# Last layer's self and cross attention of a four-layer decoder: two loops with a barrier between them, run as one

**Profile.** One profiled execution on the slowest core, in us unless ns is written; L12 is line 12 of the kernel. 1 busy time (PEld: TensorE's weight loads), 2 busy tenths in 40 slices (PEclk: granted clock), 3 DMA queues, 4 the chain that ended last, 5 costly groups with the idle time before them and its releaser, 6 DMA issues. The chain is left out here.

```text
span 1642.6 us, 25782 instructions
## 1 busy us (share of the span) xinstructions
PE 1428.1 (87%) x8360; PEld 1030.2 (63%) x8360; DVE 1096.7 (67%) x2831; ACT 796.2 (48%) x2003; POOL 752.1 (46%) x1214
## 2 busy tenths in 40 slices
PE   6999997889999988999999698556888777789999
PEld 4666764578888852333377587434666555568887
DVE  6877776357677669889845735675866588954222
ACT  3444442143434358788721624456777477741111
POOL 3888882056656646766712122434656423320000
PEclk9999997899999995555599899769999989999999
DMA  7000002100000016555450000020423264310000
GB/s 274 26 8 8 1 1 77 45 15 7 1 8 1 1 27 116 92 98 85 89 197 1 0 1 0 4 109 15 64 53 60 45 154 108 61 14 1 7 7 13
DMA packets 168836, 77.87 MB, mean 47 GB/s; under 512 B 156928, under 2 KB 161408, under 8 KB 167552
## 3 DMA queue, kind: packets, MB, share of 16 engines
q1 hardware_dynamic: 168704, 76.23, 19.9%
HBM read 37.40 MB, written 1.05 MB: 23 GB/s over the span
## 5 line engine op out<-in xcount | busy, mean ns | idle before, releaser
L101 PE MATMUL banks<-normed_t,arena_a 128*128 128x256 f32 x1120 | 257.3, 385 | 2.5 <-PEq L3667 2.5
L464 POOL TENSOR_TENSOR lut_weights<-lut_weights,arena_b 128x536 f32<-128x536 f32 x128 | 181.5, 1418 | 122.3 <-DVE arena_b L454 113.1
L101 PEld LDWEIGHTS banks<-normed_t,arena_a 128*128 128x128 f32 x1120 | 215.3, 193 | 33.0 <-issue 3.1
L596 POOL TENSOR_SCALAR work<-work,small 128x256 f32<-128x256 f32 (+1 forms) x384 | 175.1, 474 | 41.8 <-DVE small L588 41.8
L101 PE MATMUL banks<-arena_a 64*128 64x512 bf16 (+1 forms) x384 | 163.4, 545 | 16.4 <-ACT arena_a L1748 8.4
L1748 ACT ACTIVATE arena_a<-banks,work 128x1024 uint8<-128x1024 f32 x128 | 154.0, 1204 | 42.3 <-DVE work L1686 36.0
L1684 DVE TENSOR_REDUCE work<-banks 128x1 f32<-128x1024 f32 x128 | 155.4, 1214 | 19.5 <-PE banks L101 19.4
L1787 POOL TENSOR_SCALAR arena_a<-arena_a 128x1024 bf16<-128x1024 uint8 x128 | 132.3, 1045 | 55.0 <-DMA arena_a<-arena_a 54.8
L107 PE MATMUL banks<-identity,work 128*128 128x128 f32 x1000 | 139.1, 281 | 19.7 <-ACT work L541 6.2
L576 ACT ACTIVATE work<-banks,small 128x256 f32<-128x256 f32 (+1 forms) x258 | 114.8, 453 | 69.0 <-DVE small L563 55.4
L107 PEld LDWEIGHTS banks<-identity,work 128*128 128x128 f32 x1000 | 115.7, 144 | 41.9 <-issue 15.2
(11 more groups left out here) (467 smaller groups left out, 3187.7 us busy)
## 6 DMA issues: line engine op xcount, KB each, us to landing
arena_a<-in_L3f_wg SPq DMA_DIRECT2D x8, 512.0 KB, 3.9
arena_b<-in_lut_idx SPq DMA_DIRECT2D x8, 268.0 KB, 3.2
arena_b<-in_L_wqn SPq DMA_DIRECT2D x4, 512.0 KB, 10.2
arena_b<-in_L_wo SPq DMA_DIRECT2D x4, 512.0 KB, 13.0
arena_a<-in_L_wq SPq DMA_DIRECT2D x1, 2048.0 KB, 7.5
arena_a<-in_L_wo SPq DMA_DIRECT2D x1, 2048.0 KB, 12.5
arena_a<-arena_a SPq DMA_TRANSPOSE x128, 2.5
arena_b<-in_L2f_gv SPq DMA_DIRECT2D x1, 2048.0 KB, 7.9
```

What stands on the lines that cost most here:

```text
L101: ins = t.matmul(out, lhs_t, rhs, start=start and i == 0, stop=stop and i == n - 1)
L464: g.tensor_tensor(o, o, lut_t[j % 2], ALU.add).then_inc(*summed.up(c * LUT + j))
L596: ins = g.tensor_scalar(e[:, c], e[:, c], A.rl[n % 2][:, 2 * hh + i:2 * hh + i + 1], 0.0, ALU.mult, ALU.add)
```

**Starting point.**

- runs: 1650.1, 1638.38, 1649.34 us; median 1649.34 us
- profiled execution: 1643.9 us, span 1642.6 us, granted clock 0.891
- busy over the whole span: PE 87%, PEld 63%, DVE 67%, ACT 48%, POOL 46%
- last self maxima / first cross maxima: 1289.34 us / 1313.83 us into the span

**Task.**

```python
x = x + _L3_attn_ref(_layernorm(x, axis=-1), w_qkv, b_qkv, w_out, b_out)
x = x + _L3_xattn_ref(_layernorm(x, axis=-1), ctx_2048, mask_BxSxS2_ff0, wq, bq, wk, bk, wv, bv, wo, bo)
x = x + _L3_ffn_ref(_layernorm(x, axis=-1), ...)

# self: causal softmax
scores = einsum('bhql,bhkl->bhqk', q, k) / sqrt(16)
scores = where(q_ind < k_ind, -10000.0, scores)
combined = einsum('bhqk,bhkl->bhql', softmax(scores), v)
return combined @ w_out + b_out

# cross: the query and output products on rows rounded to 8-bit integers
q = _w8a8_linear(x, wq, bq);  k = cond @ wk.T + bk;  v = cond @ wv.T + bv
scores = einsum('bhnd,bhld->bhnl', q, k) * inv_sqrt_d + mask[:, None]
o = einsum('bhnl,bhld->bhnd', softmax(scores), v)
return _w8a8_linear(o, wo, bo)
```

**Change tried.** The two attentions become one stage. Each engine runs one loop from n = -33 to 48, in which iteration n does the self work of iteration n + 33 and, from n = 0, the cross work of n; the barrier is gone. The first cross scores come in the iteration two behind the last self scores. The cross part takes its exponential buffers and its transposed-probability buffers from those of the self part, with waits on the last self units in place of the barrier, and continues the ring of three score banks. The output buffers `ot` of the cross part move. The cross maxima are kept negated: the combined instruction is written with scale -1.0 and a minimum in place of a maximum, so that it leaves negated masked scores and their smallest value, and ScalarE's exponential has scale -1.0, so that L3392 and the wait before it go. The SyncE queue issues all transposes of the self part, then those of the cross part; the weights of the expert network are loaded from cross pair m = 4 on, after a wait on the last self output product and on the last quantised rows of the cross input, ahead of the transposes of that pair (before: from m = 0). That last quantising moves from n = 9 to n = 11 on VectorE.

```diff
+            self.after = turns_of.s if turns_of else None
@@ probability turns, tensor
-            if n:
-                t.wait_ge(*(yield (p_t_a if hh else p_t_v), A.s, n - 1))
+            if n or A.after:
+                t.wait_ge(*(yield (p_t_a if hh else p_t_v), *((A.s, n - 1) if n else (A.after, UNITS - 1))))
@@ probability turns, vector and scalar
+        elif A.after:
+            v.wait_ge(*(yield mixed, A.after, UNITS + n - 2))
@@ scores of the cross part
-            if free := score_bank_free(A, u, hh, empties):
-                t.wait_ge(*(yield free))
+            z = 2 * u + hh - len(SCORE_BANKS)
+            t.wait_ge(*(yield (empties, A.s, z // 2, z % 2) if z >= 0 else (exped, A.after, UNITS + z // 2, z % 2)))
...
+    cross_a.eb, cross_a.pt = [self_a.eb[k] for k in (4, 5, 0, 1)], self_a.pt
+    cross_ot = [work[:, 5120:6144], work[:, 1024:2048]]
@@ self part, tensor (vector, scalar and gpsimd likewise)
-                if n == 33:
-                    yield from cross_turned_tensor(0)
-                if n in (35, 37):
-                    yield from cross_project_tensor((n - 35) // 2)
-            yield MEET
+            if n == 31:
+                yield from cross_turned_tensor(0)
@@ self part, scalar
-                if n == 34:
+            if n == 32:
                     yield from cross_turned_scalar(0)
@@ cross part
-        FIRST = 4
+        AT = UNITS + 1
@@ added_maxima
+                else:
+                    v.wait_ge(*(yield p_in_psum, A.after, UNITS - 3 + u, hh))
+                    v.wait_ge(*(yield exped, A.after, UNITS - 2 + u, 1))
                 for i in range(TB):
-                    v.tensor_tensor_reduce(..., 1.0, -3.0e38, ALU.add, ALU.max, m[:, i:i + 1])
+                    v.tensor_tensor_reduce(..., -1.0, 3.0e38, ALU.add, ALU.min, m[:, i:i + 1])
                 masked.all(s, u, hh)
-                v.wait_ge(*masked.now())
-                v.tensor_scalar(m, m, -1.0, None, ALU.mult).then_inc(*neg_max.up(s, u, hh))
@@ exponentials
-                a.wait_ge(*(yield neg_max, s, u, hh))
+                a.wait_ge(*(yield masked, s, u, hh))
-                    ins = a.activation(e[:, c], e[:, c], ACT.Exp, bias=m[:, 2 * hh + i:2 * hh + i + 1])
+                    ins = a.activation(e[:, c], e[:, c], ACT.Exp, bias=m[:, 2 * hh + i:2 * hh + i + 1], scale=-1.0)
@@ cross tensor
-            for n in range(FIRST, LAST):
+            for n in range(-AT, LAST):
+                yield from self_scores(n + AT)
                 if 0 <= n - 4 < UNITS:
                     yield from narrow_scores_tensor(N, n - 4, masked)
+                if n + AT < SELF_LAST:
+                    yield from self_tensor(n + AT)
+                if n < 0:
+                    continue
@@ cross vector
-                if n == 9:
+                if n == 11:
                     yield from cross_integers_vector(3, nf)
@@ cross gpsimd
-                    if b == NB - 1:
-                        g.wait_ge(*(yield normed_a, s, b))
+                    g.wait_ge(*(yield normed_a, s, b))
@@ sync
             for m in range(UNITS // 2):
-                if m >= 2:
-                    yield from narrow_turns_sync(N, m)
-                load_last(m)
+                yield from narrow_turns_sync(self_n, m)
+            for m in range(UNITS // 2):
+                if m == 4:
+                    sp.wait_ge(*(yield out_made, A.after, NB - 1))
+                    sp.wait_ge(*(yield vs, s, "integers", (NB - 1) * TB - 1))
+                if m >= 4:
+                    load_last(m - 4)
+                yield from narrow_turns_sync(N, m)
```

More of the change, by code:

```diff
@@ L540, in probability_turns_scalar @@
             a.wait_ge(*(yield mixed, A.s, n - 2))
+        elif A.after:
+            a.wait_ge(*(yield mixed, A.after, UNITS + n - 2))
         a.copy(A.pt[(2 * n + 1) % 4][:, 0:c], banks[5].f[:, 0:c]).then_inc(*p_t_a.up(A.s, n))
@@ L2889, in causal_scores_tensor, with cross_score_bank @@
             on_diagonal(id_100, above[2], False, True).then_inc(*scored.up(A.s, u, hh))
+    def cross_score_bank(u, hh):
+        return score_bank(UNITS + u, hh)
     def narrow_scores_tensor(N, u, empties):
@@ L2897, in narrow_scores_tensor @@
             h = 2 * (u % 2) + hh
-            if free := score_bank_free(A, u, hh, empties):
-                t.wait_ge(*(yield free))
+            z = 2 * u + hh - len(SCORE_BANKS)
+            t.wait_ge(*(yield (empties, A.s, z // 2, z % 2) if z >= 0 else (exped, A.after, UNITS + z // 2, z % 2)))
             for i in range(TB):
-                o = score_bank(u, hh)[:, i * S:(i + 1) * S]
+                o = cross_score_bank(u, hh)[:, i * S:(i + 1) * S]
                 ins = t.matmul(o.rearrange("p (j q) -> p j q", j=TB), q5[:, i, h], k5[:, :, h], start=True, stop=True)
@@ L3160, in vector @@
[L3160 to L3217, removed]
-                if n == 34:
[L3219 to L3244, removed]
-                    g.wait_ge(*(yield normed_a, s, b))
[L3246 to L3249, removed]
-                if n in (35, 36, 37, 38):
-                    yield from cross_parts_gpsimd((n - 35) // 2, (n - 35) % 2)
-            yield MEET
@@ L3254, in sync, with tensor @@
-        def sync():
-            for m in range(UNITS // 2):
-                yield from narrow_turns_sync(N, m)
-            for m in range(2):
-                yield from narrow_turns_sync(cross_n, m)
-            yield MEET
-        return tensor, vector, scalar, gpsimd, sync
+        def tensor(n):
+            if n == 0:
+                t.wait_ge(*(yield loaded[9], "all"))
+            if 0 <= n - 8 < UNITS:
+                yield from heads_tensor_of_pair(n - 8)
+            if n < UNITS and n % 2 == 0:
+                yield from qkv_tensor(n // 2)
+            if batch_at(n) is not None:
+                yield from out_tensor(batch_at(n))
+            if n == 1:
+                yield from norm_tensor(s, nf, heads_bank, [3], by_scalar=True)
+            if n - 2 in WEIGHTS:
+                yield from cross_weights_tensor(A, WEIGHTS.index(n - 2))
+            if 0 <= n - 6 < UNITS:
+                yield from share_turns_tensor(A, n - 6)
+            if n == 31:
+                yield from cross_turned_tensor(0)
@@ new lines, in vector @@
+        def vector(n):
+            if n == 0:
+                v.wait_ge(*(yield loaded[9], "all"))
+            if 0 <= n - 7 < UNITS:
+                yield from probability_turns_vector(A, n - 7)
+            if 0 <= n - 4 < UNITS:
+                yield from maxima(n - 4)
+            if 0 <= n - 5 < UNITS:
+                yield from sums_vector(A, n - 5)
+            if 0 <= n - 1 < UNITS and n % 2 == 0:
+                yield from parts_vector(N, n // 2 - 1, 2)
+            if n < UNITS and n % 2 == 0:
+                yield from qkv_vector(n // 2)
+                v.wait_ge(*vs.now())
+                yield from parts_vector(N, n // 2, 0)
+            if n < UNITS and n % 2:
+                yield from parts_vector(N, n // 2, 1)
+            if batch_at(n) is not None:
+                yield from out_vector(batch_at(n))
+            if n in WEIGHTS:
+                yield from cross_weights_vector(WEIGHTS.index(n))
+            if n == 11:
+                b4 = W["b10"][:, 0:4 * 192].rearrange("p (g c) -> p g c", g=4)[:, :, 0:64]
+                v.wait_ge(*(yield loaded[10], "all"))
+                v.tensor_scalar(b4, b4, HD ** -0.5, None, ALU.mult).then_inc(*vs.up(CROSS, "bias"))
+            if n in (21, 29, 40):
+                yield from cross_integers_vector((n - 21) // 8, cross_nf)
@@ new lines, in scalar @@
+        def scalar(n):
+            if n == 0:
+                yield from norm_scalar(s, nf, None, [3], both=True)
+            if n == 1:
+                yield from turned_scalar(s, 3, heads_bank)
+            if n - 3 in WEIGHTS:
+                yield from cross_weights_scalar(A, WEIGHTS.index(n - 3))
+            if n in (19, 27, 35):
+                yield from norm_scalar("l3x", cross_nf, None, [(n - 19) // 8], both=True)
+            if 0 <= n - 10 < UNITS and n % 2 == 0:
+                yield from heads_copied((n - 10) // 2)
+            if 0 <= n - 7 < UNITS:
+                yield from probability_turns_scalar(A, n - 7)
+            if 0 <= n - 1 < UNITS and n % 2 == 0:
+                yield from parts_scalar(N, n // 2 - 1, 2)
+            if 0 <= n - 4 < UNITS:
+                yield from exponentials_scalar(A, n - 4)
+            if n < UNITS and n % 2 == 0:
+                a.wait_ge(*(yield vs, s, "qkv", n // 2))
+                yield from parts_scalar(N, n // 2, 0)
+            if n < UNITS and n % 2:
+                yield from parts_scalar(N, n // 2, 1)
+            if n == 32:
+                yield from cross_turned_scalar(0)
@@ new lines, in gpsimd @@
+        def gpsimd(n):
+            if n == 0:
+                for r in vs_:
+                    g.memset(r, 0.0).then_inc(*gs.up())
+                g.wait_ge(*gs.now())
```

(68 more changed lines are left out.)

**Outcome.** Change in run time: -0.91%.

The changed kernel took 1631.71 us (median of 9 runs, 1625.02 to 1635.52) against 1647.69 us for the kernel before (9 runs, 1638.02 to 1650.1): ratio 0.9909, 95% interval 0.9886 to 0.9932, so 15 us less, give or take 4. The forecast was 1632 us. The profiled execution has a span of 1631.6 us against 1642.6.

The account below looks back on a forecast made before the run. VectorE was taken to set the pace mid cross part, with nothing full around the barrier. Barrier 11 us plus negation 9 us less transposes 3 us saves 17 us: 1649.34 to about 1632 us, range 1616 to 1646 us.

Parts of the forecast that it names:

- The negation: Cross part: L3392 and the wait before it hold VectorE 0.26 us, 64 times; removing them was taken to save 9 us.
- The full price of 16.6 us: Cross part: 64 holds of VectorE of 0.26 us each, counting only where VectorE is full.
- The barrier: Between self and cross loops: removing it would give 15 us, taken as 11 us because shared iterations carry more work.
- The first term: From last self to first cross maxima: 24.5 us shrinks to two iterations, about 9 us, which would give 15 us.
- the second: Iterations shared by both parts carry more on VectorE and TensorE, and drained work remains, so 15 us becomes 11 us.
- The late transposes: Cross pair 4: transposes queue behind the wait for last quantised rows and the first weight load; 3 us lost once.
- The sum: Whole kernel: 11 + 9 - 3 = 17 us saved, giving about 1632 us.

**Why the prediction was right.**

**The result.** The changed kernel took 1631.71 us against 1647.69, 15 us saved by the ratio (11 to 19), and 15.8 us when measured once more; forecast were 17 us and 1632 us. The main cause is in two nearly equal parts: the one loop without the barrier saved 11.9 us by itself (7.2 to 16.6), the negated maxima 9.1 us by themselves (3.6 to 14.3), and together they save 15 to 16 us.

**The negation, forecast 9 us of 16.6 us of VectorE's time.** The mechanism was that VectorE, the busiest engine of the cross part, loses the time that the negation holds it. It was shown. An instruction and a wait that held VectorE 64 times were taken away, and with the barrier left in place the kernel was 9.1 us faster; cross units 8 to 31 went from 102.1 to 94.4 us. With an instruction of the same length that nothing waits for, put in the negation's place in the changed kernel, 6.9 us were saved, no more than with the one loop and the real negation (11.9); and with VectorE held for 0.95 us per group the kernel was 43.9 us slower than the changed one. So VectorE's time is what counts, and no gain from an earlier start of ScalarE can be seen.

The full price of 16.6 us was a little high. The hold is 0.26 us only where the other head's maxima follow; where another instruction follows, as here in the kernel before, it is 0.19 to 0.20 us:

```profile
1440.31 0.08 DVE L3388 DVE_READ_ACCUMULATOR2_ANT small<- 128x1 f32 x1
1440.43 0.17 DVE L3392 TENSOR_SCALAR small<-small 128x2 f32<-128x2 f32 x1
1440.50 0.35 DVE L2838 CAST big_a<-big_b 128x128 bf16<-128x128 f32 x2
```

Each kind comes 32 times, so about 15 us in all, of which 9.1 us came out as time: 61%, but the interval of 3.6 to 14.3 us would allow a quarter as well as nearly all. That 9 was forecast and 9.1 measured is partly luck. The long hold is known better: 43.9 us of 60, 73%. The rest went into waits. In cross units 8 to 31 VectorE waited for TensorE in the kernel before (total us, times, longest):

```profile
DVE work L3388 <- PE banks L2902: 3.1, 4, 1.9
DVE big_b L3018 <- PE banks L101: 2.1, 2, 1.8
DVE work L534 <- PE banks L107: 2.0, 3, 1.0
DVE small L3326 <- PE banks L107: 1.4, 3, 1.0
```

and with the negation alone taken out:

```profile
DVE work L3388 <- PE banks L2902: 5.4, 4, 2.2
DVE work L534 <- PE banks L107: 3.3, 3, 2.1
DVE big_b L3018 <- PE banks L101: 3.2, 5, 0.7
DVE small L3326 <- PE banks L107: 1.3, 5, 0.6
DVE arena_b L3372 <- PE banks L101: 0.4, 2, 0.2
```

The sums are 8.6 and 13.6 us. The hold taken out of these 24 units is about 11 us; the units took 7.7 us less, and the waits for TensorE grew by 5.0 us, which accounts for it within 2 us. In the kernel with one loop the worth of the negation is less well known: the difference to the one loop alone is 3 to 4 us, to the kernel with the neutral instruction 8 to 9 us, each uncertain by 6 us or more.

**The barrier, forecast 15 us less 4 us given back.** The gap between the two loops was to shrink from 24.5 us to two iterations, and the shared iterations to give some of it back. The first term was right and the second too small. From the last self unit's maxima to the first cross unit's the time fell from 25.1 to 10.8 us, 14.3 us; the first four cross units, which now share their iterations with the self part's leftovers, went from 15.0 to 22.4 us, so 7.4 us were given back, not 4. The drained work did not go away: TensorE did 146 matmuls in those four units where it had done 78. The net over handover and first four units is 6.9 us in the changed kernel. With the loop alone it is only 1.9 us (12.3 + 25.8 against 25.1 + 14.9). VectorE, with the negations, was busy for 1.4 us more there than in the changed kernel, and TensorE took 2.9 us more for the same 146 matmuls at a granted clock of 0.88 in place of 1.00; which of the two led is not shown. The self part itself took about 2 us more where the first cross stages run in its last units (144.3 to 144.6 us in four traces, 147.1 in the first trace of the changed kernel, where the clock was partly lower) than where they don't (142.2 to 142.7 in three). When the cross part was started two iterations later, the handover grew by over 9 us and the kernel was only 2 to 3 us slower: what an iteration of overlap saves in the handover, its neighbours largely pay.

**The late transposes, forecast 3 us lost.** The forecast held that the transposes of cross pair 4 would queue behind the new wait for the quantised rows and behind the first load of weights. This did not happen, and it is the term that failed. The SyncE queue of the changed kernel in order of time, from the transposes of pair 3 to those of pair 4:

```profile
1331.50 2.63 SPq L2871 DMA_TRANSPOSE lut_weights<-big_a  x2
1334.23 0.53 SPq L313 DMA_DIRECT2D arena_a<-in_L3f_wg  x1
1334.80 0.43 SPq L314 DMA_DIRECT2D arena_a<-in_L3f_w  x1
1338.57 2.61 SPq L2871 DMA_TRANSPOSE lut_weights<-big_a  x2
```

The first load (L313) was issued 0.10 us after the transposes of pair 3, so the new wait did not hold the queue. The queue was then idle for 3.3 us, until ScalarE had split the part that is to be transposed. On the chain that ended last the split stands right before the transpose:

```profile
1338.15 0.41 ACT big_a L2853 x2
...
1339.85 5.15 DMA lut_weights<-big_a
```

The transpose took 5.15 us, where that of the same pair took 3.22 us in the kernel before, and TensorE waited 2.1 us for it. In the second trace of the changed kernel it did not wait for this pair at all. Over all cross units no time was lost either. Who waited for whom from the first to the last cross maxima in the changed kernel (the second name is what ended the wait; total us, times, longest):

```profile
PEld banks L2910 <- DMA lut_weights<-big_a: 3.9, 6, 1.1
...
PEld bank L2910 <- DMA lut_weights<-big_a: 2.6, 2, 2.1
```

and in the kernel before:

```profile
PEld banks L2902 <- DMA lut_weights<-big_a: 5.9, 6, 2.2
...
PEld bank L2902 <- DMA lut_weights<-big_a: 2.9, 4, 1.8
```

TensorE's weight loads waited 6.5 us in all for transposes, against 8.8 us before.

**The sum.** The forecast was 17 us: 8 for the one loop (15 less 4 given back, less 3 for the transposes) and 9 for the negation. Measured are 11.9 and 9.1 alone, 15 to 16 together. The total was right partly because errors lay against each other: no 3 us were lost to transposes, but the two gains, run together, gave 5 to 6 us less than their sum. Whether they truly overlap stays open, since each part alone is known to about 5 us only. What also stays open is where the one loop's own gain lies: its trace shows 9.0 us less from the first self maxima to the first addition of the network, only 1.9 us of it in the handover and the first four cross units and 6.4 us in cross units 4 to 31. There VectorE waited 6.0 us for TensorE in place of 11.7. But two traces of one and the same changed kernel differ by 2.6 us in these units, and the one loop brings with it that the expert network's weights are loaded later (from cross pair 4 on, not from pair 0), which no run took back by itself.

**Two parts with different limits.** The self part of the kernel before was busiest on TensorE (125.4 of 142.4 us, VectorE 101.2), cross units 8 to 31 on VectorE (90.9 of 102.1 us, TensorE 78.8):

```profile
1146.30:1288.70 142.40, 125.38 (x1061) 96.24 (x1060) 101.17 (x283) 100.98 (x380) 86.17 (x186) 0.99 0.34 57
```

The Trainium skill, Perfetto Trace Analysis, section Optimization Strategy, says that where the most contended engine changes over time, interleaving those regimes may improve performance. The runs are in line with it: with the self part's end and the cross part's start interleaved the kernel was 11.9 us faster. They also show the price, 7.4 us given back in the shared iterations.

**What to carry to other kernels.**

When a barrier between two pipelines goes, count the gap that closes, and then the drained work that is laid into the neighbour's first iterations: here about half of the 14.3 us came back. An instruction of 0.2 us on the busiest engine of a stage is worth taking out if it runs 64 times, but price it below its full time (here about 60% for the short hold, 73% for the long one) unless the engine never waits. And a wait added ahead of a queue costs only what it outlasts: look first for what the queue waits for anyway. Here that was ScalarE's split, 3.3 us after the queue had gone idle.

**What had not been expected.**

The granted clock fell when VectorE was held for longer. With VectorE held 0.95 us per group TensorE's mean clock over cross units 8 to 31 was 0.81 in place of 0.96, and nearly the same matmuls kept it busy for 91.8 us (604 in the trace) in place of 77.1 us (625): with a slower feeder the engine that it feeds ran slower too. The clock also differs between executions with the same hold: it was 0.96 in the trace with the negation back and 0.90 in the one with the neutral instruction. The executions of one kernel also spread widely here: 1634.84 to 1658.78 us over 35 runs of the kernel before, so that effects below about 5 us could not be told apart by twelve runs.
